# A running maximum over runs of ordered edges in the attention passes of a graph kernel

**Trace summary.** The page is one execution under the profiler, slowest core; times in us unless marked ns, Lnnn a source line. Parts: engine busy times, 40 slices in busy tenths (PEclk is TensorE's granted clock), DMA queues, the critical chain, the costliest instruction groups (busy, mean ns, idle before and its releaser), DMA issues. The chain is left out here.

```text
span 5652.8 us, 87547 instructions
## 1 busy us (share of the span) xinstructions
PE 3733.7 (66%) x18941; PEld 2627.4 (46%) x18941; DVE 3877.1 (69%) x11128; ACT 2112.1 (37%) x6995; POOL 3579.5 (63%) x3698
## 2 busy tenths in 40 slices
PE   1567666667657777677398666666667566656667
PEld 0355555455434444444245544444445344444445
DVE  5589999999767777777686765555554455555556
ACT  0289999999345555555131000000003000000004
POOL 1177777777077777777331377777772777777762
PEclk9789999999878888888698888878888778888779
DMA  1344444444144444444301633333332333333332
GB/s 38 105 124 125 126 127 126 126 126 127 53 127 127 126 127 125 127 126 127 111 0 40 163 106 105 105 105 105 105 105 75 109 105 105 105 105 105 105 91 94
DMA packets 286473, 602.78 MB, mean 107 GB/s; under 512 B 71335, under 2 KB 144357, under 8 KB 286390
## 3 DMA queue, kind: packets, MB, share of 16 engines
q0 software_dynamic: 169600, 466.20, 31.2%
q1 hardware_dynamic: 99654, 120.05, 7.0%
q10 hardware_dynamic: 17136, 15.63, 0.8%
HBM read 555.40 MB, written 46.21 MB: 106 GB/s over the span
## 5 line engine op out<-in xcount | busy, mean ns | idle before, releaser
L900 POOL DMA_INDIRECT work<-rows_gat,idx_ring x1760 | 1749.9, 994 | 840.5 <-issue 443.0
L1787 POOL DMA_INDIRECT work<-rows_gin,gin_idx x1764 | 1670.9, 947 | 788.0 <-issue 670.7
L1905 PE MATMUL psum<-work,hot 128*128 128x257 f32 (+1 forms) x3528 | 1256.3, 517 | 802.9 <-DMA work<-rows_gin,gin_idx 417.8
L1846 DVE SCALAR_TENSOR_TENSOR arena<-arena,step_same,psum 128x257 f32 (+1 forms) x1764 | 849.5, 482 | 951.5 <-PE psum L1905 734.0
L1905 PEld LDWEIGHTS psum<-work,hot 128*128 128x128 f32 x3528 | 872.5, 263 | 1154.6 <-issue 576.1
L1102 PE MATMUL psum<-arena,hot 128*128 128x258 f32 (+1 forms) x3520 | 1097.0, 442 | 261.6 <-DVE arena L962 215.0
L962 DVE SCALAR_TENSOR_TENSOR arena<-arena,psum 128x129 f32 (+1 forms) x2640 | 952.8, 389 | 122.5 <-PE psum L1102 54.2
L1151 ACT ACTIVATE arena<-hot,arena 128x128 f32<-128x128 f32 x2640 | 793.7, 387 | 520.0 <-DVE arena L932 477.7
L1102 PEld LDWEIGHTS psum<-arena,hot 128*128 128x128 f32 x3520 | 671.2, 213 | 553.6 <-DVE arena L962 333.6
L1174 ACT ACTIVATE arena<-work,arena 128x129 f32<-128x129 f32 (+1 forms) x2640 | 891.9, 425 | 11.0
L1087 PE MATMUL psum<-ident,arena 128*128 128x128 f32 x2640 | 445.6, 315 | 392.7 <-DVE arena L976 253.1
(11 more groups left out here) (293 smaller groups left out, 3520.5 us busy)
## 6 DMA issues: line engine op xcount, KB each, us to landing
arena<-dl_rows SPq DMA_DIRECT2D x220, 256.0 KB, 3.7
work<-rows_gin,gin_idx POOLq DMA_INDIRECT x1764, 2.8
work<-rows_gat,idx_ring POOLq DMA_INDIRECT x1760
rows_gat<-work SPq DMA_DIRECT2D x49, 130.0 KB, 1.9
rows_gat<-work SPq DMA_DIRECT2D x49, 129.0 KB, 2.2
rows_gin<-arena ACTq DMA_DIRECT2D x49, 128.5 KB, 3.5
x_rows<-arena ACTq DMA_DIRECT2D x49, 128.0 KB, 2.3
work<-x_rows SPq DMA_DIRECT2D x49, 128.0 KB, 3.7
```

The lines of the kernel that those rows point to most:

```text
L900: nc.gpsimd.indirect_dma_start(ring[:, c, j], None, table, bass.IndirectOffsetOnAxis(ap=idx_ring[:, c, j:j + 1], axis=0)).then_inc(rows_in ...
L1787: nc.gpsimd.indirect_dma_start(ring[:, c, j], None, table, bass.IndirectOffsetOnAxis(ap=idx_ring[:, c, j:j + 1], axis=0)).then_inc(rows_in ...
L1846: nc.vector.scalar_tensor_tensor(own, own, same[:, j:j + 1], sums(j), ALU.mult, ALU.add)\
L1905: nc.tensor.matmul(sums(j), pick[:, c % 2, j], ring[:, c, j], start=True, stop=True)\
```

**Old kernel.**

| | before |
|---|---|
| time, median of 3 runs | 5662.81 us |
| lowest and highest | 5645.93 and 5677.08 us |
| the profiled execution's own time | 5654.63 us |
| span of the profiled execution | 5652.8 us |
| busy share of the span: TensorE, VectorE, ScalarE, GpSimd | 66%, 69%, 37%, 63% |

**Task.**

```python
def gat_layer(x, W, a_l, a_r, b, src, dst, num_nodes):
    heads, d = a_l.shape
    z = (x @ W).reshape(num_nodes, heads, d)
    el = jnp.einsum('nhd,hd->nh', z, a_l)
    er = jnp.einsum('nhd,hd->nh', z, a_r)
    e = el[src] + er[dst]
    e = jnp.where(e > 0, e, 0.2 * e)
    m = jax.ops.segment_max(e, dst, num_segments=num_nodes)
    ex = jnp.exp(e - m[dst])
    s = jax.ops.segment_sum(ex, dst, num_segments=num_nodes)
    alpha = ex / s[dst]
    msg = z[src] * alpha[:, :, None]
    out = jax.ops.segment_sum(msg, dst, num_segments=num_nodes)
    return out + b[None, :, :]
```

**Change tried.** In an attention pass the masked matrices, their transposes and the maximum along them go. Instead, TensorE turns the el of a group's 8 steps to rows (8 x 128 for each head), VectorE runs one scan along each row that starts anew where a run of equal destinations begins, TensorE turns the result back, VectorE keeps it at the last edge of each run and sets zero elsewhere, and 8 small products with the one-hot matrices put each run's maximum at its destination. The plan at the start makes two more tables (where runs begin and end), one of them in DRAM; two more small DMAs per group and head bring it in. The row of numbers that the one-hot compare reads is copied to PSUM once per pass. The sums use four PSUM banks and no longer three. The flag now tells whether destinations are out of order, no longer blocks; `bucket_edges`, which runs only then, orders in two rounds (its diff is left out).

```diff
         self.ones = self.sb("ones", [P, P])
-        self.iota_col = self.sb("iota_col", [P, P])
+        self.iota_wide = self.sb("iota_wide", [P, P + 1])
...
         self.step_reset = self.sb("step_reset", [P, SK])
         self.step_sel = self.sb("step_sel", [NB, SK])
+        self.step_last = self.sb("step_last", [P, SK])
         self.unordered = self.sb("unordered", [1, 1], I32)
         self.step_at = self.sb("step_at", [1, SK], I32)
         self.order_at = self.sb("order_at", [1, NB, 2], I32)
...
+        self.reset_rows = nc.dram_tensor("reset_rows", (SK, P), F32).ap()
...
     f_src, f_dst, b_dst = scratch(SK), scratch(SK), scratch(SK // 2, BF16)
+    same, last_of = (t.bitcast(F32).rearrange("p (c e) -> p c e", e=P) for t in (g_src, g_dst))
...
             dve.wait_ge(next_in, 16)
-            nc.vector.tensor_single_scalar(next_i[0:EP, :], e_next[0:EP, :], P.bit_length() - 1, ALU.arith_shift_right)
-            dve.drain()
-            nc.vector.tensor_tensor(next_i[0:EP, :], blk_i[0:EP, :], next_i[0:EP, :], ALU.is_gt)
+            nc.vector.tensor_tensor(next_i[0:EP, :], e_dst[0:EP, :], e_next[0:EP, :], ALU.is_gt)
             dve.drain()
             nc.vector.tensor_reduce(disorder[0:EP, :], next_i[0:EP, :], AX.X, ALU.max)
...
             last.then_inc(flipped, 1)
+            pe.wait_ge(runs_set, 1)
+            for c in range(TC):
+                last = nc.tensor.transpose(core.psum[:, 6 * 512 + c * P:6 * 512 + (c + 1) * P], last_of[:, c], core.ident[:])
+            last.then_inc(flipped, 1)
...
             nc.vector.tensor_copy(b_dst, f_dst).then_inc(shifted, 1)
+            rows = f_dst.rearrange("p (c e) -> p c e", e=P)
+            nc.vector.tensor_tensor(same[:, :, 1:P], rows[:, :, 1:P], rows[:, :, 0:P - 1], ALU.is_equal)
+            nc.vector.memset(same[:, :, 0:1], 0.0)
+            nc.vector.memset(last_of[:, :, P - 1:P], 1.0)
+            dve.drain()
+            nc.vector.tensor_scalar(last_of[:, :, 0:P - 1], same[:, :, 1:P], -1.0, 1.0, ALU.mult, ALU.add)
+            dve.drain()
+            nc.vector.tensor_scalar(same, same, -1.0, FAR, ALU.add, ALU.mult).then_inc(runs_set, 1)
             dve.wait_ge(flipped, 1)
             nc.vector.tensor_copy(core.step_idx[:], core.psum[:, 2 * 512:2 * 512 + SK])
             nc.vector.tensor_copy(core.step_dst[:], core.psum[:, 4 * 512:4 * 512 + SK])
+            dve.wait_ge(flipped, 2)
+            nc.vector.tensor_copy(core.step_last[:], core.psum[:, 6 * 512:6 * 512 + SK])
 
         @block.sync
         def _(sp):
             sp.wait_ge(shifted, 1)
...
                          b_dst.rearrange("p (c e) -> p c e", e=P)).then_inc(kept, 16)
-            sp.wait_ge(kept, 16)
+            sp.wait_ge(runs_set, 1)
+            sp.dma_start(core.reset_rows.rearrange("(c p) e -> p c e", p=P), same).then_inc(kept, 16)
+            sp.wait_ge(kept, 32)
...
@@ -835,27 +877,29 @@
         return core.arena[:, low - n:low]
 
     if attend:
-        masked = take(G4 * P).rearrange("p (j h d) -> p j h d", j=GS, h=heads)
         weighted = take(2 * GS * heads * unit).rearrange("p (r j n) -> p r j n", r=2, j=GS)
         pick_t = take(GS * P).bitcast(BF16).rearrange("p (r j e) -> p r j e", r=2, j=GS)
         dl_ring = take(GS * P).bitcast(BF16).rearrange("p (r n) -> p r n", r=2)
-        edge = take(10 * G4).rearrange("p (n j h) -> p n j h", n=10, j=GS)
-        lift = take(RING * G4).rearrange("p (r j h) -> p r j h", r=RING, j=GS)
+        edge = take(9 * G4).rearrange("p (n j h) -> p n j h", n=9, j=GS)
+        reset_ring = take(2 * heads * P)[0:GS].rearrange("p (r n) -> p r n", r=2)
+        run_top = take(heads * P)[0:GS]
+        run_ends = take(G4).rearrange("p (h j) -> p h j", h=heads)
         run_max = take(2 * heads * (GS + 1)).rearrange("p (r h j) -> p r h j", r=2, h=heads)
         kept_max = take(2 * heads * (GS + 1)).rearrange("p (r h j) -> p r h j", r=2, h=heads)
         known = take(6 * G4).bitcast(BF16).rearrange("p (r i j n) -> p r i j n", r=2, i=3, j=GS)
         scale = take(RING * G4).rearrange("p (r j h) -> p r j h", r=RING, j=GS)
-        top, lifted, slope, drop_a, drop, term, term_s, gap, gap_c, weight = (edge[:, n] for n in range(10))
+        lifted, slope, drop_a, drop, term, term_s, gap, gap_c, weight = (edge[:, n] for n in range(9))
         assert low <= AGG0
     pick = core.hot[:].rearrange("p r (j d) -> p r j d", j=GS)
     idx_ring = core.idx_ring
 
-    TURNED = 3 - heads
-    turned = core.psum[:, 0:TURNED * G4 * P].rearrange("p (r n) -> p r n", r=TURNED)
+    el_turned = core.bank(0, heads * P)[0:GS, :]
+    ends_turned = core.bank(1, G4).rearrange("p (h j) -> p h j", h=heads)
+    top = core.bank(2, G4).rearrange("p (j h) -> p j h", j=GS)
     at_edge = core.bank(4, GS * 2 * heads).rearrange("p (j n) -> p j n", j=GS)
-
-    sum_banks = (5, 6, 7)
-    late = heads == 1
+    iota_ps = core.bank(4)[:, 2 * P:3 * P]
+
+    sum_banks = (3, 5, 6, 7)
     first = 5 - heads
 
     def sums(j):
@@ -871,10 +915,10 @@
     SLOTS = NG + 2
     HALF = GS // 2
     with ExitStack() as st:
-        names = ("idx_set pick_set terms_set masked_set turned_done top_read max_set edge_done gap_set "
+        names = ("idx_set pick_set el_flipped tops_run tops_flipped ends_set top_done max_set edge_done gap_set "
                  "weight_set scale_set dl_free weighted_set lifted_set slope_set run_set part_set kept_set drop_set "
                  "fall_set term_set score_set edge_read").split()
-        (idx_set, pick_set, terms_set, masked_set, turned_done, top_read, max_set, edge_done, gap_set,
+        (idx_set, pick_set, el_flipped, tops_run, tops_flipped, ends_set, top_done, max_set, edge_done, gap_set,
          weight_set, scale_set, dl_free, weighted_set, lifted_set, slope_set, run_set, part_set, kept_set,
          drop_set, fall_set, term_set, score_set, edge_read) = sems(
             nc, st, " ".join(f"{name}_{x}" for x in names))
@@ -883,6 +927,7 @@
         sums_done = ring_sems(nc, st, f"{name}_sums_done", GS)
         added = ring_sems(nc, st, f"{name}_added", GS)
         dl_in = ring_sems(nc, st, f"{name}_dl_in", 2)
+        reset_in = ring_sems(nc, st, f"{name}_reset_in", 2)
         block = st.enter_context(nc.Block())
 
         @block.gpsimd
@@ -911,6 +956,11 @@
                     sp.dma_start(dl_ring[:, c % 2],
                                  core.dl_rows.rearrange("k e -> (k e)")[cols(s, GS * P)].partition_broadcast(P))\
                         .then_inc(dl_in[c % 2], 16)
+
+                    ge(sp, tops_run, s - 1)
+                    for h in range(heads):
+                        sp.dma_start(reset_ring[:, c % 2, h * P:(h + 1) * P], core.reset_rows[cols(s, GS), :])\
+                            .then_inc(reset_in[c % 2], 16)
                 unrolled(sp, NG, RING, slot, 4, 2)
 
         @block.vector
@@ -920,17 +970,26 @@
 
                 ge(dve, sums_done[GS - 1], g - RING + 1)
                 nc.vector.tensor_tensor(
-                    pick[:, q], core.iota_col[:].unsqueeze(1).to_broadcast([P, GS, P]),
+                    pick[:, q], iota_ps.unsqueeze(1).to_broadcast([P, GS, P]),
                     core.step_dst[:, cols(g, GS)].unsqueeze(2).to_broadcast([P, GS, P]), ALU.is_equal)\
                     .then_inc(pick_set, 1)
 
-            def raise_terms(g, q, t):
-
-                dve.wait_ge(rows_in[q], (t + 1) * 16 * GS)
-
-                ge(dve, masked_set, 2 * (g - RING + 1))
-                nc.vector.tensor_scalar(lift[:, q], ring[:, q, :, el0:el0 + heads], core.low[:, 1:2], None, ALU.add)\
-                    .then_inc(terms_set, 1)
+            def run_tops(g, c, t):
+
+                dve.wait_ge(el_flipped, g + 1)
+                dve.wait_ge(reset_in[c % 2], (t * (RING // 2) + c // 2 + 1) * 16 * heads)
+                ge(dve, tops_flipped, g)
+                nc.vector.tensor_tensor_scan(run_top, reset_ring[:, c % 2], el_turned, 0.0, ALU.add, ALU.max)\
+                    .then_inc(tops_run, 1)
+
+            def set_ends(g):
+
+                dve.wait_ge(tops_flipped, g + 1)
+                ge(dve, top_done, g)
+                nc.vector.scalar_tensor_tensor(
+                    run_ends, ends_turned, core.low[:, 1:2],
+                    core.step_last[:, cols(g, GS)].unsqueeze(1).to_broadcast([P, heads, GS]), ALU.add, ALU.mult)\
+                    .then_inc(ends_set, 1)
 
             def slot(s, c, t):
                 new, mid, old = in_range(s, 0, NG - 1), in_range(s, 1, NG + 1), in_range(s, 2, SLOTS)
@@ -971,31 +1030,24 @@
                     return
                 if mid:
 
-                    for a in range(2):
-                        dve.wait_ge(turned_done, 2 * (s - 1) + a + 1)
-                        nc.vector.tensor_reduce(
-                            top.rearrange("p j h -> p (j h)")[:, a * (G4 // 2):(a + 1) * (G4 // 2)],
```

(142 more changed lines are left out.)

53 lines of the change are left out of this document (27 added, 26 removed).

**Forecast.** GpSimd's gathers were taken to bound both attention passes, at 10.0 us a group after the change. Sum: 5663 - 105 (gathers) - 12 (pass ends) + 6 (plan) = 5552 us; predicted 5555 us, range 5515 to 5615.

**Outcome.** New time over old: 1.004, so close to no change.

The changed kernel takes 5687.94 us (median of 6 runs, 5681.27 to 5692.36). The kernel before, run again beside it, takes 5664.81 us (6 runs). The ratio is 1.004, 95% interval 1.002 to 1.0059: slower by 0.4%, clear of the runs' spread.

The account below looks back on a forecast made before the run.

Parts of the forecast that it names:

- the 1102 us that I had forecast for it: First attention pass: groups of eight gathers go from 10.5 to 10.0 us, 58 us less over 110 groups.
- Neither engine can push the pass below the gathers' 10.0 us: Attention passes: GpSimd's gathers set 10.0 us a group, so most work removed from VectorE and ScalarE becomes idle time.
- 8.2 us a group: VectorE in the attention passes: work needed after the change, about 8.2 us of a 10.0 us group.
- 58 and 47 us: First and second attention pass: gain from gathers no longer held up by the compare, 105 us together.
- close to limiting: First attention pass: without relief VectorE, 95% busy, would nearly set the pace; ScalarE is 94% busy.
- about until the compare is over: One gather per group, begun while VectorE compares, takes 1.77 us instead of 0.94, lasting to about the compare's end.
- the scan and the small product: VectorE's new maximum: estimated 0.7 us for both per group, replacing two reductions of 1.2 us.
- Twelve us less at the passes' ends: End of each pass, two or three slots after the last gather: shorter, perhaps 12 us in all.
- The plan's 6 us: Plan at the start: some 6 us of added serial VectorE and TensorE work.
- The way to slower that I named: Five TensorE-VectorE crossings per group stretch a slot to 11 us in both passes, 5760 us; slower had chance 0.05.

Follow-up runs that it names:

- the row alone: The kernel before with only the row of numbers that the compare reads put in PSUM; 5623.92 us, ratio 0.9917 to the kernel before.

**Why the prediction was wrong.**

I forecast 5555 us, faster with a chance of 0.90; the kernel takes 5688 us, 0.4% slower. The main cause: without the 16 transposes of a slot TensorE's granted clock falls from 0.96 to 0.69 of 2.4 GHz in the first attention pass, its sums slow from 410 to 568 ns, and the pass lengthens by 45 us, from 1160 to 1205. With as many transposes of a constant put back, for nobody, the clock was 0.92, that pass 1157 us, and the kernel took 0.9907 of the time before, against 1.004 for the change. That explains why the change made the kernel slower; it does not bring the first pass to the 1102 us that I had forecast for it. Beside the clock the trace shows a second loss there, in VectorE's queue, and no run took it away.

- **"Neither engine can push the pass below the gathers' 10.0 us": the step that failed.** I held that the gathers alone set the pace, 10.0 us a group of eight; the first pass took 10.95. I counted VectorE and ScalarE and left TensorE out: its durations I took as given, and the removed transposes as relief. They were also what held the clock up. In a slot of the kernel before every window of 1 us shows 1.00; after, the pass spends some 60% of its time at 0.50 (the share that gives the mean of 0.69). The Trainium skill says the same of the mechanism ("TensorE: Matmul & The Clock Gate", Part 1): the throttled state is the default and activity releases it. The trace agrees, 0.69 against 0.96, and so do idle bf16 matmuls in the transposes' place, which brought 0.91 and 0.9935 of the time before.
- **Why a slower clock lengthens the slot.** At 0.69 no engine is full (TensorE 628 us of 750, VectorE 579, ScalarE 363). In the slot ScalarE weights rows, TensorE sums them, VectorE adds the sums and ends with the numbers from which ScalarE takes the next weights' exponentials, and each waits for the other; the sums stand in that circle. With seven of eight narrow products left out, TensorE had 124 us less to do in 750, but the clock stayed at 0.73 and a group still took 10.83 us, 10.95 with all of them; with the clock back at 0.92 and all of them in place it took 10.52. So the pace of the sums counts for more than TensorE's load.
- **A standstill that the forecast had no term for.** I took VectorE's need as its work alone, 8.2 us a group. In the first pass of the changed kernel VectorE also stands still for 2.7 to 3.0 us at each turn of its loop, once in four slots, and packets of instructions are loaded meanwhile (123 in 1090 us, 7 before); before the change a turn took 0.3 us. That is 0.7 us a slot. With the transposes of a constant it was 3.2 to 3.6 us, and the two slots beside the turn took 12.1 us, the other two 9.0 and 9.1, below the gathers' 10.0. What the pass would take without it, no run shows, nor why VectorE's loop is loaded again at each turn: it has 299 recorded instructions, 302 before.
- **The compare's row of numbers: the wait was there, its size halved, its end misread.** I forecast 58 and 47 us from gathers no longer held up. With the row alone the gathers' mean fell from 987 and 1002 ns to 946 and 953, and the kernel gained 0.83%: 40 us in the second pass, but 7 in the first, where VectorE, 95% busy, or ScalarE, 94%, was already limiting. I had called it close to limiting. I also read that the long gather lasts "about until the compare is over"; in the row that I cited it ends at 2063.49 us, 0.81 us after the compare (2062.68), and so do all 100 long gathers of that pass.
- **The forecast missed a second compare.** In the changed kernel the gathers' mean is still 976 ns in the second pass, 953 with the row alone. A bf16 compare that the change does not touch also holds up a gather; the new order of VectorE's work lets them meet more often (82 gathers of 880 above 1.02 us, 38 with the row alone), and the second pass gains 21 us and not 47. Made to take 2.48 us in place of 0.45, this compare stretched the gathers that it met to about 3 us, to 0.1 to 0.3 us past its end. The Trainium skill ("SBUF — State Buffer", "SBUF: two separate sides") describes such a lock: VectorE and GpSimd share a pair of ports, and whoever holds it keeps it for the whole instruction. The long gathers agree in that none ends before the compare does: at its usual 0.45 us, 35 of the 82 end 0.12 to 0.13 us after it and 47 end 0.82 to 0.86 us after it.
- **The other terms were right.** VectorE's work fell from 10.0 to 8.6 us a group (579.41 us over 67.75 groups), 8.2 forecast, with the scan and the small product at 0.67 and 0.22 us. Twelve us less at the passes' ends: 9 and 3 measured. The plan's 6 us did not show: the first gather starts at 253.84 us, 254.55 before.
- **The way to slower that I named came in one pass, mostly for another reason.** A slot of 11 us came, in the first pass only. I blamed the new crossings between TensorE and VectorE; with all of them in place and the clock back, the group took 10.52 us, as before the change.

What stays open: with the clock back, the first pass still took 10.52 us a group and not 10.0. Some 0.3 us of that is gathers that were long again (a mean of 984 ns against 946, eight a group), some 0.2 us is GpSimd's wait for weighted rows beyond its usual 0.30 us before a gather. How much of either comes from VectorE's standstill, from the crossings or from the idle transposes' own time was not separated.

**What to carry to other kernels.**

Before work is taken off TensorE, look at the granted clock of that stretch and ask what keeps it up: here the matmuls that remained ran at half the clock for some 60% of the pass, and the saved work was paid back. Test it by putting idle matmuls in the place of the removed ones; if the kernel becomes faster, the clock was the price. After a change to a loop's code, look at each engine's first instruction behind the branch: an idle time that ends in "issue" there, with packets on an instruction queue, is a cost that no count of work shows. And where GpSimd's gathers set the pace, look at VectorE's long instructions that read all their operands from SBUF: the two of this kernel, an fp32 and a bf16 compare, held up the gathers that met them until after their end, and where in the slot they fell decided how often.

**What was not expected of the hardware.**

- TensorE's granted clock changes twice within an 11 us slot; the same sum takes 381 ns or 636 ns in the median.
- 172 us of matmuls for nobody in a window of 750 us made a kernel 1.3% faster.
- A bf16 compare of 1024 numbers took 0.45 us in order and 2.48 us at a stride of 256 bytes, and it held GpSimd's gathers up in both forms.
- With the same kind of loop, 299 recorded instructions and not 302, VectorE's turn took 2.9 us and not 0.3, with some five packets of instructions loaded each time.
